# Routed block: plain comparisons, rank sums on TensorE, and the gated residual on VectorE

## The diff under test

All of it is in `routed_block`. The router score is taken from the normalized rows with a weight row already multiplied by 1 + cb (`router_row`, `router`); the constant that sb adds to all scores of a batch is left away, since it changes no rank. H stays normalized only, and the affine is applied to the 128 gathered rows (`selected`). The score rows come from eight matmuls of a broadcast score column with the identity, and ScalarE copies them to SBUF. `compare` writes 0 or 1 in bf16 without an accumulated count; TensorE sums the comparisons over the tokens with a matrix of ones (`ranks`), so that ranks arrive in PSUM spread over all partitions; `one_hot` compares them with the partition's index, which gives rank by token (PT, for the scatter). TensorE transposes it, ScalarE copies the transpose (PM) and the gather follows. The gated residual, gb * (z * (1 + cb) + sb) added to X, is three steps on VectorE (`gated_h`, `shifted_h`, `x_plus_h`) where GpSimd had two. `z` of batch b+1 is now an early step, which waits for the residual of batch b-1 and no longer for its last addition. The numbers beside the steps, which set the order on each engine, are new. Constants and buffers follow (PIDX, UP, ONESB, WROW, AC in place of LOW, RANKS, ONES, CNT, RANK, DG).

```diff
-                def gated_h(n, b):
-                    wait_apart(pool, s["gathered"], b + 1)
-                    wait_apart(pool, s["rows%d" % n], 8 * (b - n) + 16)
-                    nc.gpsimd.tensor_tensor(H[n][:], H[n][:], ROWS[n][:, 2, :].unsqueeze(1).to_broadcast([P, NT, D]),
-                                            ALU.mult).then_inc(s["gated_h"], 1)
-
-                def x_plus_h(n, b):
-                    wait_apart(pool, s["gated_h"], b + 1)
-                    xb = X[:, bass.ds(b * NT, NT), :]
-                    nc.gpsimd.tensor_tensor(xb, xb, H[n][:], ALU.add).then_inc(s["x_h"], 1)
-
-                staggered(pool, [(.7, gated_h), (.8, x_plus_h)], [])
...
                 def score_rows(n, b):
-                    pe.wait_ge(s["diagonals"], b + 1)
-                    for c in range(2):
-                        last = nc.tensor.matmul(BK[n][c][:, :], ONES[:], DG[n][:, 4 * c:4 * c + 4, :], start=True,
-                                                stop=True)
+                    pe.wait_ge(s["router"], 2 * b + 2)
+                    if not first(b, 2):
+                        wait_apart(pe, s["free"], b + 1)
+                    for i in range(NT):
+                        last = nc.tensor.matmul(BK[n][i // 4][:, (i % 4) * P:(i % 4 + 1) * P],
+                                                SCR[n][:, i:i + 1].to_broadcast([P, P]), ident[:], start=True, stop=True)
                     last.then_inc(s["score_rows"], 1)
 
-                def gather(n, b):
+                def ranks(n, b):
+                    for i in range(NT):
+                        pe.wait_ge(s["compared"], NT * b + i + 1)
+                        for c in range(2):
+                            nc.tensor.matmul(BK[n][2 + c][:, :], ONESB[:], compared(n, i)[:, c * 512:(c + 1) * 512],
+                                             start=(i == 0), stop=False)
+                    for i in range(NT):
+                        last = nc.tensor.matmul(BK[n][2 + i // 4][:, (i % 4) * P:(i % 4 + 1) * P], ONESB[:],
+                                                compared(n, i)[:, NT * P:], start=False, stop=(i % 4 == 3))
+                    last.then_inc(s["ranks"], 1)
+
+                def one_hot_t(n, b):
                     pe.wait_ge(s["one_hot"], b + 1)
                     for i in range(NT):
-                        nc.tensor.matmul(BK[n][2][:, 0:D], PM[n][:, i, :], H[n][:, i, :], start=(i == 0),
-                                         stop=(i == NT - 1))
+                        last = nc.tensor.transpose(BK[n][i // 4][:, (i % 4) * P:(i % 4 + 1) * P], PT[n][:, i, :], ident[:])
+                    last.then_inc(s["one_hotT"], 1)
+
+                def gather(n, b):
+                    pe.wait_ge(s["one_hotT_out"], b + 1)
                     for i in range(NT):
-                        last = nc.tensor.transpose(BK[n][i // 4][:, (i % 4) * P:(i % 4 + 1) * P], PM[n][:, i, :],
-                                                   ident[:])
+                        last = nc.tensor.matmul(BK[n][2][:, 0:D], PM[n][:, i, :], H[n][:, i, :], start=(i == 0),
+                                                stop=(i == NT - 1))
                     last.then_inc(s["gathered"], 1)
...
-                staggered(pe, [(.27, score_rows), (.62, gather), (.69, transpose2(U, "u1T", "u1", 3, 0)), (.74, qkv)],
-                          [(.03, scores), (.2, exp_transposed),
-                           (.26, heads), (.38, transpose2(U, "headsT", "heads_out", 1, 0)), (.43, attended),
-                           (.54, transpose2(U, "u2T", "u2", 1, D)), (.6, hidden), (.65, processed), (.71, scattered)])
+                staggered(pe, [(.1, score_rows), (.31, ranks), (.36, one_hot_t), (.44, gather), (.58, transpose2(U, "u1T", "u1", 3, 0)),
+                               (.6, qkv)],
+                          [(.02, scores), (.15, exp_transposed),
+                           (.2, heads), (.27, transpose2(U, "headsT", "heads_out", 1, 0)), (.32, attended),
...
                 def z(n, b):
-                    act.wait_ge(s["free"], b + 1)
+                    act.wait_ge(s["free"], b + 1 if first(b, 2) else 2)
                     act.wait_ge(s["mean"], b + 1)
+                    if not first(b, 2):
+                        act.wait_ge(s["x_h"], b - 1)
                     for i in range(NT):
                         last = nc.scalar.activation(H[n][:, i, :], X[:, b * NT + i, :], ACT.Identity,
                                                     bias=RL[n][:, 3, i:i + 1], scale=RL[n][:, 1, i:i + 1])
-                    last.then_inc(s["z"], 1)
-
-                def selected(n, b):
-                    act.wait_ge(s["gathered"], b + 1)
-                    nc.scalar.activation(SEL[n][:], BK[n][2][:, 0:D], ACT.Copy)
-                    nc.scalar.activation(JUNK[n][:, 0, 0:D], BK[n][2][:, 0:D], ACT.Square,
+                        if i % 4 == 3:
+                            last.then_inc(s["z"], 1)
+
+                def score_rows_out(n, b):
+                    act.wait_ge(s["score_rows"], b + 1)
+                    for c in range(2):
+                        last = nc.scalar.activation(SROW[n][:, c * 512:(c + 1) * 512], BK[n][c][:, :], ACT.Copy)
+                    last.then_inc(s["score_rows_out"], 1)
+
+                def one_hot_t_out(n, b):
+                    act.wait_ge(s["one_hotT"], b + 1)
+                    for c in range(2):
+                        last = nc.scalar.activation(PM[n][:, 4 * c:4 * c + 4, :],
+                                                    BK[n][c][:, :].rearrange("p (a b) -> p a b", a=4), ACT.Copy)
+                    last.then_inc(s["one_hotT_out"], 1)
+
+                def square1(n, b):
+                    act.wait_ge(s["selected"], b + 1)
+                    nc.scalar.activation(JUNK[n][:, 0, 0:D], SEL[n][:], ACT.Square,
                                          accum_out=SM[n][:, 0, 0:1]).then_inc(s["sum1"], 1)
-                    for c in range(2):
-                        last = nc.scalar.activation(PT[n][:, 4 * c:4 * c + 4, :],
-                                                    BK[n][c][:, :].rearrange("p (a b) -> p a b", a=4), ACT.Copy)
-                    last.then_inc(s["pt"], 1)
 
...
-                staggered(act, [(.06, z), (.66, selected), (.7, copy_ut("u1T", "u1T_out", 3, 0)), (.78, qk_out)],
-                          [(.12, exp), (.22, exp_t_out), (.4, copy_ut("headsT", "headsT_out", 1, 0, OT)), (.48, square2),
-                           (.56, copy_ut("u2T", "u2T_out", 1, D)), (.61, tanh)])
+                staggered(act, [(.11, score_rows_out), (.37, one_hot_t_out), (.53, square1),
+                                (.59, copy_ut("u1T", "u1T_out", 3, 0)), (.61, qk_out)],
+                          [(.03, exp), (.16, exp_t_out), (.28, copy_ut("headsT", "headsT_out", 1, 0, OT)), (.35, square2),
...
-                def rows_of(n, v):
-                    return ROWS[n][:, v, :].unsqueeze(1).to_broadcast([P, 2, D])
-
-                def h_part(k):
+                def rows_of(n, v, m):
+                    return ROWS[n][:, v, :].unsqueeze(1).to_broadcast([P, m, D])
+
+
+                def router_row(n, b):
+                    dve.wait_ge(s["rows%d" % n], 8 * (b - n) + 16)
+                    nc.vector.tensor_tensor(AC[n][:], ROWS[n][:, 0:2, :], rows_of(n, 2, 2), ALU.mult)
+                    nc.vector.tensor_tensor(WROW[n][:], ROWS[n][:, 1, :], WR[:], ALU.mult).then_inc(s["wrow"], 1)
+
+                def router(k):
                     def step(n, b):
-                        link = Linker(dve, c_h, 4 * b + k, 2)
-                        tiles = H[n][:, 2 * k:2 * k + 2, :]
-                        if k == 0:
-                            dve.wait_ge(s["z"], b + 1)
-
-                            dve.wait_ge(s["rows%d" % n], 8 * (b - n) + 16)
-                        link(nc.vector.tensor_tensor(tiles, tiles, rows_of(n, 1), ALU.mult))
-                        link(nc.vector.tensor_tensor(tiles, tiles, rows_of(n, 0), ALU.add))
-                        for i in range(2 * k, 2 * k + 2):
+                        dve.wait_ge(s["wrow"], b + 1)
+                        dve.wait_ge(s["z"], 2 * b + k + 1)
+                        if k == 0 and not first(b, 2):
+                            wait_apart(dve, s["one_hot"], b - 1)
+                        for i in range(4 * k, 4 * k + 4):
                             last = nc.vector.scalar_tensor_tensor(
                                 out=JUNK[n][:].rearrange("p a b -> p (a b)")[:, i * D:(i + 1) * D], in0=H[n][:, i, :],
-                                scalar=1.0, in1=WR[:], op0=ALU.mult, op1=ALU.mult, accum_out=SCR[n][:, i:i + 1])
+                                scalar=1.0, in1=WROW[n][:], op0=ALU.mult, op1=ALU.mult, accum_out=SCR[n][:, i:i + 1])
                         last.then_inc(s["router"], 1)
-                        link.done()
-                        if k == 3:
-                            dve.wait_ge(s["router"], 4 * b + 4)
```

(155 more changed lines are left out.)

5 lines of the change are left out of this document (removed).

## The computation

```python
# x: [8, 1024, 256]; sb, cb, gb: modulation vectors per batch element, [8, 1, 256]
h = _layernorm(x, axis=-1) * (1 + cb) + sb
x = x + gb * _L0_ffn_ref(h, ...)

def _L0_ffn_ref(x, w_router, W_qkv, W_out, g1, g2, W1, W2, W3):
    scores = x @ w_router                      # [8, 1024]
    _, idx = jax.lax.top_k(scores, CAP)        # CAP = 128
    x_sel = jnp.take_along_axis(x, idx[:, :, None], axis=1)
    h = rmsnorm(x_sel, g1)
    ...                                        # causal attention of 16 heads of 16 on the 128 rows
    x_attn = o @ W_out.T
    h2 = rmsnorm(x_sel + x_attn, g2)
    x_ff = jax.nn.silu(h2 @ W1.T) * (h2 @ W2.T) @ W3.T
    x_proc = x_sel + x_attn + x_ff
    return x.at[jnp.arange(Bq)[:, None], idx].set(x_proc)
```

## Baseline

| what | value |
|---|---|
| median of 3 runs | 2284.77 us (2278.34 to 2287.66) |
| time of the profiled execution | 2279.21 us |
| its span | 2277.5 us |
| PE busy | 1672.5 us, 73% |
| DVE (VectorE) busy | 1442.1 us, 63% |
| ACT (ScalarE) busy | 1373.4 us, 60% |
| POOL (GpSimd) busy | 345.2 us, 15% |
| the page's first 40th to last: ACT in tenths | 0099999999999999999931222022202137555630 |

### Its profile

One profiled execution on the slowest core, in us unless ns is written; L12 is line 12 of the kernel. 1 busy time (PEld: TensorE's weight loads), 2 busy tenths in 40 slices (PEclk: granted clock), 3 DMA queues, 4 the chain that ended last, 5 costly groups with the idle time before them and its releaser, 6 DMA issues. The chain is left out here.

```text
span 2277.5 us, 29527 instructions
## 1 busy us (share of the span) xinstructions
PE 1672.5 (73%) x10214; PEld 967.2 (42%) x10222; DVE 1442.1 (63%) x3213; ACT 1373.4 (60%) x1226; POOL 345.2 (15%) x372
## 2 busy tenths in 40 slices
PE   4579796969888896977551677676667758899982
PEld 4323342424333342433131555455555634555552
DVE  2747475565847475562136667766776349999975
ACT  0099999999999999999931222022202137555630
POOL 0113132222313132221111011101110100000000
PEclk9769999999999899999875667666766778988986
DMA  3300000000000000000010000000000000100010
GB/s 122 102 1 1 1 1 2 1 2 1 1 2 1 2 1 2 1 1 1 1 58 14 1 8 8 0 7 7 7 0 7 1 19 1 37 18 18 18 37 20
DMA packets 30852, 30.49 MB, mean 13 GB/s; under 512 B 2628, under 2 KB 29936, under 8 KB 30704
## 3 DMA queue, kind: packets, MB, share of 16 engines
q1 hardware_dynamic: 30704, 28.57, 4.0%
HBM read 20.08 MB, written 8.49 MB: 13 GB/s over the span
## 5 line engine op out<-in xcount | busy, mean ns | idle before, releaser
L375 ACT ACTIVATE a_TP<-SC 128x2048 f32<-128x2048 f32 x288 | 565.2, 1962 | 116.8 <-PE SC L481 116.3
L381 ACT ACTIVATE a_TP<-a_TP 128x2048 f32<-128x2048 f32 x288 | 576.5, 2003 | 0.0
L503 PE MATMUL OB<-a_TP,a_VA 128*17 128x512 f32 (+3 forms) x3072 | 330.5, 528 | 3.1 <-POOL a_TP L350 3.1
L481 PE MATMUL SC<-a_QT,a_KT 64*128 64x512 f16 (+3 forms) x1536 | 187.4, 346 | 167.0 <-ACT a_TP L375 165.2
L350 POOL TENSOR_SCALAR_AFFINE_SELECT a_TP<-a_TP 128x512 f32<-128x512 f32 x256 | 190.4, 762 | 714.0 <-ACT a_TP L381 714.0
L481 PEld LDWEIGHTS SC<-a_QT,a_KT 64*128 64x128 f16 x1536 | 53.6, 97 | 396.9 <-ACT a_TP L375 367.7
L432 PE MATMUL AUX<-a_WQKV,a_HT 128*128 128x512 f32 x256 | 126.7, 622 | 4.9 <-DVE a_VR L669 3.8
L700 DVE COPY a_OS<-OB 128x512 f32<-128x512 f32 x64 | 44.0, 687 | 129.8 <-PE OB L503 128.9
L503 PEld LDWEIGHTS OB<-a_TP,a_VA 128*17 128x17 f32 x3072 | 62.7, 99 | 140.4 <-issue 113.6
L1003 PE MATMUL r_BK<-ident,r_U 128*128 128x128 f32 x48 | 16.0, 437 | 143.4 <-DVE r_U L1252 112.8
L968 POOL TENSOR_TENSOR r_H<-r_H,r_ROWS 128x2048 f32<-128x2048 f32 x8 | 36.0, 4506 | 502.9 <-PE r_BK L995 502.9
(11 more groups left out here) (306 smaller groups left out, 3416.2 us busy)
## 6 DMA issues: line engine op xcount, KB each, us to landing
X<-in_L_attn_x_dram SPq DMA_DIRECT2D x8, 1024.0 KB, 5.5
out_dram<-t_EKV SPq DMA_DIRECT2D x8, 1024.0 KB, 4.4
wmod<-in_L_wmod_dram SPq DMA_DIRECT2D x2, 1536.0 KB, 8.0
r_ROWS<-mod_dram SPq DMA_DIRECT2D x8, 384.0 KB, 6.6
r_N<-in_L_ffn_W_dram SPq DMA_DIRECT2D x2, 640.0 KB
r_NQ<-in_L_ffn_W_qkv_dram SPq DMA_DIRECT2D x1, 768.0 KB
r_N<-in_L_ffn_W_dram SPq DMA_DIRECT2D x1, 682.0 KB
a_Z<-in_L_attn_w_q_dram SPq DMA_DIRECT2D x1, 256.0 KB, 2.9
```

The source lines that it names most:

```text
L375: nc.scalar.activation(TP[:, u % NTP], SC[:], ACT.Tanh, scale=1.0 / (50.0 * DK ** 0.5 * SPLIT_SCALE ** 2)).then_inc(s_th, 1)
L381: nc.scalar.activation(t, t, ACT.Exp, scale=50.0).then_inc(s_ex, 1)
L481: last = nc.tensor.matmul(SC[:, j, at:at + n], KT[rows, pair, i * P:(i + 1) * P], QT[rows, pair, n0:n0 + n], start=True, stop=True)
L503: last = nc.tensor.matmul(OB[m % 2][32 * j:32 * j + DK + 1, to:to + n], VA[:, i, 4 * q + j, :], TP[:, u % NTP, j, at:at + n], start=(i == ...
```

## Timing with the edit

About level: a run takes 0.27% less time than it did.

The changed kernel took 2275.64 us (median of 19 runs), the kernel before 2283.5 us beside it: a ratio of 0.9973, 95% interval 0.9963 to 0.9982. It is faster by about 8 us, and the forecast was 2272 us.

What follows compares the result with a forecast made beforehand. Nothing saturated: each routed batch was one chain through VectorE and TensorE, two interleaved. About 17 us saved and 17 us added left later batches near 75 us; the first kept 13 us: 2285 - 13 = 2272 us, range 2238 to 2304.

Steps and rivals of the forecast that it cites:

- the savings of a batch: Routed block: stall ended, affine off all of H, cheaper comparisons and no diagonals were to take about 17 us off each batch.
- new work and waits: Routed block: rank sums, one-hot transpose, score-row copies, VectorE residual passes and a later tail were to add about 17 us.
- the first batch: Routed block's first batch: with no older one beside it, it was to keep its savings, about 13 us.
- The rank sums: TensorE, between comparisons and one-hot: ranks summed only behind the previous batch's heads (6.8 us), needing 6 us.
- the stall: VectorE's reciprocal square root: one-element steps slowed while GpSimd runs its residual operations, put at 7 us a batch.
- on its way from its scores to the next one-hot: Front of a batch: cheaper comparisons, against rank sums behind the heads and score-row copies; some 3 us net saved.
- behind the one-hot: From one-hot to next scores: transpose, residual pass and later tail were to add some 10 us a batch.
- transpose: Ahead of the gather: transposing the one-hot and copying it was to add 2 us a batch.
- residual pass: VectorE: the residual's three passes move there at 2.3 us each, one of them ahead of the second norm.
- tail: End of the older batch: starts later, with first norm behind the tanh and next batch's statistics (6 us) ahead of gating.
- The comparisons: VectorE's comparing of scores: from 13.9 us to an estimated 9 us a batch, without counts and with scores in SBUF.
- The way to a slower kernel: Routed block: new order makes both batches wait, TensorE stays at low clock; 80 us a batch, about 2305 us, chance 0.28.

## Looking back

### Why the prediction came out right, and where it was off

The prediction said that the savings of a batch (17 us) would be eaten by new work and waits of the same size (17 us), that only the first batch would keep its gain (13 us), and so 2272 us. The changed kernel took 2275.6 us beside 2283.5 us. The forecast was right that the savings would be eaten, and where; that it came within 4 us is in part luck, since errors of 2.6 and 5 us a batch pulled against each other.

- **What made it faster: the first batch.** With no older batch beside it, it reached its attention scores in 52.0 us, where it took 67.9 us before. These 15.9 us (13 were forecast) are more than the whole gain of 8 us.
- **What ate the rest: above all the program order that the change came with.** In the steady part a batch took 76.65 us, where it took 74.96 us before; no change had been forecast. The rank sums stood behind the older batch's heads, the square of the gathered rows behind the tanh, and the gating behind the next batch's statistics. With the heads moved ahead the changed kernel took 2219.0 us; with square and gating moved ahead it took 2235.7 us; with both it took 2171.7 us. Not one operation differs between these kernels and the changed one: 104 us hung on order alone. The heads had held up the old kernel, too (its score rows stood behind them); what better places for them would have brought there, no run shows.
- **Two terms were too small, and their errors cancelled in part.** By its terms, a batch was to lose 7 us by the stall and some 3 us net on its way from its scores to the next one-hot, and to gain some 10 us behind the one-hot (transpose, residual pass, tail). Measured were 9.6 us, 3.9 us and 15.3 us. The last one is mis-sized most: from the one-hot to the next batch's attention scores the old kernel took 32.8 us, 23.2 us with only the residual moved, and the changed kernel 38.5 us. Square and gating moved ahead took 6.4 us of that off, and the first residual pass moved behind the second norm 2.4 us; the remaining 6 us are new work and waits that no run divides.
- **The stall under GpSimd's passes was real and was undersized.** While GpSimd ran its two passes over X, VectorE's one-element steps took 1.45 us in the mean and not 0.16 us. The prediction put this at 7 us a batch. With only the residual moved to VectorE the old kernel took 2209.3 us, 71 us less, or 8.9 us a batch (9.5 us in the steady part). It is no matter of total work: with the passes left on GpSimd but started later, beside operations that read PSUM, the old kernel took 2217.1 us. With three passes put back on GpSimd the changed kernel took 2315.6 us. The Trainium skill says on its page "SBUF — State Buffer", section "Who interferes with whom", that a VectorE instruction with two SBUF inputs contends with a GpSimd instruction that reads SBUF, and that the port pair which they share is an exclusive lock. The traces agree: a 128x256 operation with two SBUF inputs took 4.51 us beside such a pass, and one with an input in PSUM 0.42 us.
- **The terms that were sized right.** The comparisons took about 8.5 us (9 forecast), a residual pass 2.28 us (2.3), and the rank sums some 6.3 us, from 1505.2 to 1511.5 us (6). The prediction left out a wait for the modulation rows, 9.5 us in six batches; loading them earlier, on top of the better orders, took the kernel from 2161.0 to 2139.8 us.
- **The way to a slower kernel came half true.** The prediction named the two waits at the tail (norm behind tanh, gating behind statistics), with TensorE at its low clock in the gaps, as its way to 80 us a batch. Both waits were there, and single batches took 75.0 to 78.4 us.

So the change holds two large effects of opposite sign. Against the old order with the residual moved (2209.3 us) the rest of the change costs 66 us in the order that it came with; in a better order the same operations take 2171.7 us, and 2139.8 us with the first residual pass behind the second norm and the rows loaded earlier.

### What to carry to other kernels

When a change rewrites operations and their order at once, cost them apart: a step that waits in an in-order list holds all that stands behind it, and here moving such steps brought 104 us without one operation made cheaper. Read the rows for a tiny operation that takes microseconds; what runs beside it on GpSimd, and whether it reads two tensors of SBUF, tells whether to move the work or only its time. In an interleaved loop, sum the first pass and the steady part separately.

### What the runs showed of the hardware

- A one-element operation with two SBUF inputs took up to 4.34 us beside a GpSimd pass over SBUF of 4.5 us, and a 128x512 one reading PSUM kept its 0.74 us. One-element steps of 0.15 us with a single SBUF input ran on as well (two of them, at 1473.36 and 1473.55 us of the kernel with three passes put back on GpSimd).
- TensorE's clock had no price in the sum: the same 32 projection matmuls took 3.84 us at a granted clock of 1.00 (2.4 GHz) close behind the hidden layer, with square and gating moved ahead, and 6.41 us at 0.58, for the most part at 1.2 GHz, behind a wait of 4.21 us in the changed kernel. So this wait was paid for twice, with 2.5 us a batch more in the mean of six batches. That is 15 us, more than the 12 us by which moving square and gating ahead beat its forecast of 28 us; that the clock is what made up the difference is not shown.
